# Sort stage of a graph network: rows of the first 48 edge columns by a separate path, node features loaded after the clearing

**Profile.** The page is one execution under the profiler, slowest core; times in us unless marked ns, Lnnn a source line. Parts: engine busy times, 40 slices in busy tenths (PEclk is TensorE's granted clock), DMA queues, the critical chain, the costliest instruction groups (busy, mean ns, idle before and its releaser), DMA issues. The chain is left out here.

```text
span 3087.2 us, 55760 instructions
## 1 busy us (share of the span) xinstructions
PE 2000.3 (65%) x15416; PEld 1437.8 (47%) x15416; DVE 1767.9 (57%) x3504; ACT 976.9 (32%) x3085; POOL 1576.0 (51%) x1526
## 2 busy tenths in 40 slices
PE   5340000058788888789668849995666666648997
PEld 1340000034444444467543428884666666535665
DVE  7630000035555554469459978878999998674332
ACT  1000000034444444224133420005666666312333
POOL 0877777767766666300000026626777776003554
PEclk8555555578987777789789979998999999759999
DMA  4100000046655555500011149967777777042333
GB/s 147 47 6 7 7 7 6 7 165 203 205 191 192 188 191 186 112 8 0 20 31 35 35 98 249 252 156 269 229 229 229 235 228 207 4 168 71 57 57 47
DMA packets 175335, 368.94 MB, mean 120 GB/s; under 512 B 41736, under 2 KB 104443, under 8 KB 172920
## 3 DMA queue, kind: packets, MB, share of 16 engines
q1 hardware_dynamic: 104456, 212.58, 22.3%
q0 software_dynamic: 70768, 155.01, 19.6%
HBM read 259.29 MB, written 108.16 MB: 119 GB/s over the span
## 5 line engine op out<-in xcount | busy, mean ns | idle before, releaser
L590 POOL DMA_INDIRECT g<-z_rows,dst_all x464 | 442.5, 954 | 187.2 <-issue 133.2
L346 POOL DMA_INDIRECT rec_sorted<-rec_in,row x416 | 425.7, 1023 | 201.0 <-issue 130.5
L2046 POOL DMA_INDIRECT e_g<-y_rows,dst_all x348 | 404.0, 1161 | 165.8 <-issue 97.2
L2058 ACT ACTIVATE e_ohs<-e_oh,rec 128x64 f32<-128x64 f32 x1392 | 345.0, 334 | 201.4 <-DVE e_oh L2073 198.3
L2135 PE MATMUL bank<-e_prod,e_oh 128*64 128x128 f32 x928 | 192.2, 291 | 192.5 <-DVE e_prod L2091 192.5
L773 DVE TENSOR_TENSOR acc<-acc,bank 128x129 f32 x464 | 134.5, 290 | 299.8 <-PE bank L836 212.8
L797 PE MATMUL bank<-ident,e_attr 128*128 128x128 f32 x29 | 11.0, 379 | 446.0 <-ACT e_attr L687 446.0
L836 PE MATMUL bank<-g,oh 128*64 128x129 f32 x1856 | 231.4, 338 | 98.2 <-DVE acc L773 75.1
L612 POOL DMA_INDIRECT far<-y_rows,dst_all x116 | 137.5, 1185 | 295.7 <-DVE mx_qt L1776 252.4
L746 DVE MEMSET acc<- 128x6579 f32 x1 | 5.5, 5541 | 438.2 <-issue 438.2
L836 PEld LDWEIGHTS bank<-g,oh 128*64 128x64 f32 x1856 | 114.8, 157 | 249.7 <-issue 130.2
(11 more groups left out here) (431 smaller groups left out, 5087.8 us busy)
## 6 DMA issues: line engine op xcount, KB each, us to landing
w_rows<-e_wout SPq DMA_DIRECT2D x116, 512.0 KB, 3.3
e_w<-w_rows SPq DMA_DIRECT2D x116, 512.0 KB, 4.0
mx_shf<-q_rows SPq DMA_DIRECT2D x192, 125.0 KB, 6.2
e_g<-g_rows SPq DMA_DIRECT2D x29, 512.0 KB
g_rows<-far POOLq DMA_DIRECT2D x14, 1024.0 KB, 8.3
ex_w<-in_L_ffn_W SPq DMA_DIRECT2D x16, 512.0 KB, 10.3
g<-z_rows,dst_all POOLq DMA_INDIRECT x464, 3.3
rec_sorted<-rec_in,row POOLq DMA_INDIRECT x416, 2.1
```

The source lines that it names most:

```text
L346: nc.gpsimd.indirect_dma_start(out=c.rec_dram, out_offset=bass.IndirectOffsetOnAxis(ap=row[0:n, t:t + 1], axis=0), in_=rec_in[0:n, t, :], ...
L590: nc.gpsimd.indirect_dma_start(out=slots[j % UN], out_offset=None, in_=table, in_offset=bass.IndirectOffsetOnAxis(ap=c.dst_all[:, j:j + 1] ...
L2046: nc.gpsimd.indirect_dma_start(out=g[:, u, :], out_offset=None, in_=c.y_dram, in_offset=bass.IndirectOffsetOnAxis(ap=c.dst_all[:, j:j + 1] ...
L2058: r = nc.scalar.activation(ohs[:, u % 8, d, :], oh[:, u, :], ACT.Copy, scale=flat(rec, j)[:, R_SH + 1 + d:R_SH + 2 + d])
```

**Starting point.**

| what | value |
|---|---|
| median of 3 runs | 3088.22 us (3078.27 to 3091.76) |
| the profiled execution, its own time | 3088.93 us |
| its span | 3087.2 us |
| granted TensorE clock, mean | 0.805 of full |
| first and last scatter start | 75.4 and 630.8 us |
| scatters, GpSimd busy and idle before them | 425.7 and 201.0 us (130.5 of it "issue", 70.5 the rows) |
| GpSimd busy from 210 to 620 us | 308.1 of 410 us, 322 instructions |
| VectorE, TensorE and ScalarE in that stretch | 0.0 us each |
| clearing DMAs, issue to landing | 7.7 to 38.2 us, the last issued at 40.6 us |

**Task.**

```python
# first edge layer
XF = jnp.matmul(x, filters)
msgs = edge_weight[:, None] * XF[edge_col]
out = jax.ops.segment_sum(msgs, edge_row, num_segments=N_NODES)
```

**Patch.** The first 48 columns get their ranks ten buckets to a bank: one matmul over 480 columns for the rank inside the column, one with a matrix of ones on a product `sel` (the offsets times a selector of buckets) for the offset. Five reductions over ten buckets and one over five give their maximum, and their rows are made at once. The loop over 50 buckets does the other 368 columns. The scatters wait for the first rows, and from column 48 on for the rest. The load of the node features is issued behind the clearing.

```diff
--- before.py
+++ after.py
@@ -223,6 +223,10 @@
         hi_f = sb("hi_f", [KH2, ET])
         pick_row = sb("pick_row", [P, NK, P], BF16)
         iota_tile = sb("iota_tile", [NK, ST])
+        SL, PER = 48, 10
+        ones_b = sb("ones_b", [KH2, P], BF16)
+        sel = sb("sel", [KH2, NK, SL], BF16)
+        part = sb("part", [P, NK // PER, SL])
         past = sb("past", [NK, ST])
         pos = sb("pos", [P, ET])
         posi = sb("posi", [P, ET], I32)
@@ -263,6 +267,9 @@
         s_rank = c.sem("s_rank")
         s_rank_used = c.sem("s_rank_used")
         s_pick = c.sem("s_pick")
+        s_sel = c.sem("s_sel")
+        s_soon = c.sem("s_soon")
+        s_part = c.sem("s_part")
         s_ewz = c.sem("s_ewz")
         s_ew = c.sem("s_ew")
         s_row = c.sem("s_row")
@@ -294,11 +301,10 @@
             sp.dma_start(dst_i[0:EREST, ET - 1:ET], a["dst_rest"]).then_inc(s_dst, 16)
             sp.dma_start(rec_in[:, 0:ET - 1, :], a["rec_cols"]).then_inc(s_rec, 16)
             sp.dma_start(rec_in[0:EREST, ET - 1, :], a["rec_rest"]).then_inc(s_rec, 16)
-            sp.dma_start(c.x[:, :, :], rows(a["x"])).then_inc(s_x, 16)
-
             zr = c.rec_dram.rearrange("(p s r) f -> p s (r f)", p=P, s=4)
             for s in range(4):
                 sp.dma_start(zr[:, s, :], zeros[:, :]).then_inc(s_zero, 16)
+            sp.dma_start(c.x[:, :, :], rows(a["x"])).then_inc(s_x, 16)
             for h in range(2):
                 for to, of in enumerate((0, 2, 3, 1)):
                     sp.dma_start(c.ew3[h * MUL:h * MUL + MUL, to * MUL:(to + 1) * MUL],
@@ -322,6 +328,7 @@
             nc.gpsimd.memset(rec_in[:, ET - 1, :], 0.0)
             nc.gpsimd.memset(src_i[:, ET - 1:ET], NONE).then_inc(s_const, 1)
             nc.gpsimd.memset(c.ones[:, :], 1.0)
+            nc.gpsimd.memset(ones_b[:, :], 1.0)
             nc.gpsimd.memset(c.ident[:, :], 0.0)
             nc.gpsimd.memset(c.ltri[:, :], 1.0)
             nc.gpsimd.memset(pick[:, :], 0.0).then_inc(s_const, 1)
@@ -342,6 +349,8 @@
             pool.wait_ge(s_row, 1)
 
             for t in range(ET):
+                if t == SL:
+                    pool.wait_ge(s_row, 2)
                 n = EREST if t == ET - 1 else P
                 nc.gpsimd.indirect_dma_start(
                     out=c.rec_dram, out_offset=bass.IndirectOffsetOnAxis(ap=row[0:n, t:t + 1], axis=0),
@@ -413,23 +422,38 @@
             v.scalar_tensor_tensor(out=off_hl[64:KH2, :], in0=hi_f[64:KH2, :], scalar=-256.0, in1=off[64:KH2, :],
                                    op0=ALU.mult, op1=ALU.add).then_inc(s_off, 1)
             v.tensor_scalar(off_hl[0:64, :], hi_f[0:64, :], 256.0, None, ALU.mult).then_inc(s_off, 1)
+
+            def rows_of(at):
+                link(v.tensor_scalar(posi[:, at], pos[:, at], -BIG, None, ALU.add))
+                v.tensor_scalar(lo[:, at], posi[:, at], P - 1, None, ALU.bitwise_and)
+                link(v.tensor_scalar(hi[:, at], posi[:, at], 7, None, ALU.arith_shift_right))
+                v.scalar_tensor_tensor(out=row[:, at], in0=lo[:, at], scalar=float(ST), in1=hi[:, at],
+                                       op0=ALU.mult, op1=ALU.add).then_inc(s_row, 1)
+
+            dve.wait_ge(s_pick, 2)
+            dve.wait_ge(s_off, 2)
+            v.tensor_tensor(sel[:, :, :], pick_row[0:KH2, :, 0:SL], bcast(off_hl[:, 0:SL].unsqueeze(1), [KH2, NK, SL]),
+                            ALU.mult).then_inc(s_sel, 1)
+            for q in range(NK // PER):
+                dve.wait_ge(s_soon, q + 1)
+                v.tensor_reduce(part[:, q, :], bank[q][:, 0:PER * SL].rearrange("p (b t) -> p t b", b=PER), X,
+                                ALU.max).then_inc(s_part, 1)
+            dve.wait_ge(s_part, NK // PER)
+            link(v.tensor_reduce(pos[:, 0:SL], part[:, :, :].rearrange("p q t -> p t q"), X, ALU.max))
+            rows_of(slice(0, SL))
             link(v.tensor_tensor(last[:, :], bank[6][0:NK, 0:1], tiles[0:NK, :], ALU.add))
 
             v.tensor_scalar(past[:, :], iota_tile[:, :], last[:, 0:1], None, ALU.is_ge).then_inc(s_past, 1)
-            v.memset(pos[:, :], 0.0).then_inc(s_rank_used, 1)
+            v.memset(pos[:, SL:], 0.0).then_inc(s_rank_used, 1)
             for b in range(NK):
                 dve.wait_ge(s_rank, b + 1)
                 dve.wait_ge(s_rank_used, b + 1)
-                v.tensor_tensor(pos[:, :], pos[:, :], bank[b % 2][:, 0:ET], ALU.max).then_inc(s_rank_used, 1)
+                v.tensor_tensor(pos[:, SL:], pos[:, SL:], bank[b % 2][:, SL:ET], ALU.max).then_inc(s_rank_used, 1)
             dve.wait_ge(s_rank_used, NK + 1)
             dve.wait_ge(s_bkt, 1)
             v.tensor_copy(c.bucket_of[:, :], bank[7][0:1, 0:ST])
 
-            link(v.tensor_scalar(posi[:, :], pos[:, :], -BIG, None, ALU.add))
-            v.tensor_scalar(lo[:, :], posi[:, :], P - 1, None, ALU.bitwise_and)
-            link(v.tensor_scalar(hi[:, :], posi[:, :], 7, None, ALU.arith_shift_right))
-            v.scalar_tensor_tensor(out=row[:, :], in0=lo[:, :], scalar=float(ST), in1=hi[:, :],
-                                   op0=ALU.mult, op1=ALU.add).then_inc(s_row, 1)
+            rows_of(slice(SL, ET))
 
             dve.wait_ge(s_x, 16)
             layer_norm_stats(c, dve, link, stats, varp)
@@ -498,11 +522,19 @@
             mm(bank[6][0:KH2, 0:1], ltri_2[:, :], tiles[0:NK, :], start=True, stop=True).then_inc(s_first, 1)
             pe.wait_ge(s_off, 2)
             pe.wait_ge(s_pick, 2)
+            pe.wait_ge(s_sel, 1)
+            for q in range(NK // PER):
+                at = slice(q * PER, (q + 1) * PER)
+                to = bank[q][:, 0:PER * SL].rearrange("p (b t) -> p b t", b=PER)
+                mm(to, ltri_b[:, :], inb[:, at, 0:SL], start=True, stop=False)
+                mm(to, ones_b[:, :], sel[:, at, :], start=False, stop=True).then_inc(s_soon, 1)
             for b in range(NK):
-                if b >= 2:
+                if b < 2:
+                    pe.wait_ge(s_part, b + 1)
+                else:
                     pe.wait_ge(s_rank_used, b)
-                mm(bank[b % 2][:, 0:ET], ltri_b[:, :], inb[:, b, :], start=True, stop=False)
-                mm(bank[b % 2][:, 0:ET], pick_row[0:KH2, b, :], off_hl[:, :], start=False, stop=True).then_inc(s_rank, 1)
+                mm(bank[b % 2][:, SL:ET], ltri_b[:, :], inb[:, b, SL:], start=True, stop=False)
+                mm(bank[b % 2][:, SL:ET], pick_row[0:KH2, b, :], off_hl[:, SL:], start=False, stop=True).then_inc(s_rank, 1)
             pe.wait_ge(s_past, 1)
             mm(bank[7][0:1, 0:ST], c.ones[0:NK, 0:1], past[:, :], start=True, stop=True).then_inc(s_bkt, 1)
```

**After the run.** Run time went down by 0.6%.

| | median us | runs |
|---|---|---|
| before | 3077.82 (3047.0 to 3094.21) | 20 |
| after | 3053.99 (3047.43 to 3066.87) | 20 |

The ratio is 0.994, 95% interval [0.9919, 0.9961]: 18.5 us less by the ratio, 12 to 25 us by its interval, and 23.8 us between the medians. The kernel before, timed again beside it, came out lower than the 3088 us of its first three runs. The profiled execution after took 3065.09 us, near the top of its 20 runs; its span is 3063.4 us and its mean granted clock 0.819.

A forecast was written before the change was run, and what follows sets the result against it. The prediction took a serial chain to bound the stretch: VectorE's counting and ranks, then 416 GpSimd scatters. 3088 - 29.7 (earlier first scatter) + 1 (rank additions beside scatters) = 3059 us, 3048 to 3071 in 8 of 10 cases.

The forecast's parts named there:

- The main cause: Sort stage: whatever brings the first of 416 chained GpSimd scatters forward moves all that follows; 29.7 us gained.
- The length of the short way: Sort stage, ready offsets to first scatter: product, matmuls, maxima, short operations and scatter start take 9.6 us together.
- The other columns' rows: Sort stage: ranks of the columns after the first 48 ready near 80 us, long before scatter 48 at 106.
- The order of the loads: Start of kernel: with node features behind, the clearing lands near 27 us; without that move the gain is 4 us less.
- Scatters beside the rank additions: Sort stage: rank additions, one operand in PSUM, run beside 26 scatters; a cost of 1 us was taken.
- the strongest way to no gain: Sort stage: rank additions hold every scatter beside them, doubling 27; 34 us lost, 3092 us; no separate chance given.
- The two long stalls: Sort stage: scatters stall beside long VectorE operations on two SBUF operands, 7.03 us beside one of 6.83; these remain.
- The price that was not in the sum: Stages behind the scatters: all was to move with the first scatter; the sum held no cost there.
- the earlier start: Sort stage: first scatter near 45.7 instead of 75.4 us, 29.7 us gained.

**Why the prediction held, and which of its steps did not.**

The change makes the row numbers of the first 48 edge columns in a short way of their own, and 3059 us were forecast, 29 us under the 3088 of before. Measured were 3054 us, against 3077.8 for the kernel before beside it: 23.8 us less by the medians, 18.5 by the ratio (12 to 25). That the time came within 5 us of the forecast is in part luck: the gain was 5 to 10 us smaller than forecast, and the kernel before came out 10 us lower. The main cause is the one forecast: GpSimd's chain of 416 scatters, most of them 1.26 us apart, starts 31.1 us earlier (44.4 instead of 75.4 us) and is no longer than before (555.2 and 555.4 us), and the first edge layer waits for its end. With all the work of the change in, but the scatters waiting for all rows, the first scatter started at 80.8 us and the kernel took 3092.2 us, 34 to 38 us more than the changed one for 36.4 us of later start.

- **The length of the short way.** From the ready offsets to the first scatter 9.6 us were summed, 8.8 came. The product of selector and offsets was taken as at most 2.6 us by a float32 product of two SBUF operands, and 1.41 us were measured for 2,400 bf16 elements. The matmuls into five banks (4.2, where five times the 0.8 it names is 4.0; measured 4.15 us), the small operations behind them (1.3 and 1.3) and the start of the scatter (0.9 and 0.9) were right. Another 0.4 us came from outside the sum: the offsets were ready at 35.6 us and not at 36.0.
- **The other columns' rows.** Forecast near 80 us, long before scatter 48 needs them; 79.1 us, and that scatter started at 105.6 with no wait. Right.
- **The order of the loads.** The node features are now loaded behind the clearing of the table, which was to land near 27 us; it landed at 26.9. It was said that without this move the gain would be 4 us less. That was too small: with the old order the first scatter waited until 53.4 us for the clearing, 9.0 us later. The landing was read off the slice at which the bulk of the traffic ended (49 us), and the last of it lands at 53.1 us. The forecast of the time did not hang on this, since the move was in. The move alone is worth nothing (ratio 1.0001, first scatter 75.4 us).
- **Scatters beside the rank additions.** VectorE's 50 additions over the other columns now run beside the first scatters. 1 us was taken for that, and the strongest way to no gain was that they hold every scatter back (34 us). The scatters keep 1.26 us from start to start beside them, but for one step of 1.67: nearly nothing. The two long stalls beside VectorE's 6.83 us operations stayed, 6.96 and 6.55 us.
- **The price that was not in the sum.** The forecast let everything behind the scatters stay as it was. It did not: the loop of the first edge layer, whose code is the same, takes 22.68 instead of 22.18 us a round at the low clock, because VectorE's program has twelve more instructions ahead of it. Twelve idle memsets added to the kernel before give the same 22.68 us; ten matmuls added to TensorE's program leave 22.18. Were all 27 inner rounds low-clock ones, that would be 13 us; in the traces 9 to 13 are with the longer round and 11 to 20 without. At about the same granted clock the layer takes 636.9 us with the ten matmuls (0.85) and 650.4 with the memsets (0.84). At equal mean clock of the whole kernel the price is about 8 us with the memsets and 10 us with the scatters waiting for all rows, both estimates. In the times as they are some of it is paid back: the kernels with the longer round were granted 0.814 to 0.819 of the clock in the mean, the kernel before 0.812. What is left is uncertain, as the four kernels with the longer round show (us, later or slower with a plus; the price is the time less the start):

| kernel | first scatter | time by medians | time by ratio (interval) | price |
|---|---|---|---|---|
| the change | -31.1 | -23.8 | -18.5 (-25 to -12) | 7 or 13 |
| the short way with the old order of loads | -22.0 | -16.9 | -19 (-29 to -9) | 5 or 3 |
| the change, scatters wait for all rows | +5.4 | +10.8 | +15 (+6 to +25) | 5 or 10 |
| before, with twelve memsets | +0.4 | +5.4 | +2 (-7 to +10) | 5 or 1 |

The longer round is shown; the size of its price in the whole kernel is an estimate, some 5 to 10 us.

So the mechanism held, the earlier start was undersized by 1.4 us (31.1 against 29.7), and the price of the twelve further instructions of VectorE, which the sum put at nothing, was missed. Still open: why twelve more instructions for VectorE cost this, and at which count they do not. No run varied the count. The Trainium skill (Advanced Engine Details and Errata, ISA Cache) tells of an instruction cache of two lines of 256 instructions each; no run here shows whether the twelve moved a boundary of it into the loop.

**What to carry to other kernels.**

Where one engine works through a long list and the next stage waits for its end, hand it the first part as soon as it can start: here 48 of 416 rows for 8.8 us of work bought 31 us, and the rest was ready long before it was needed. Look at every other thing the first item waits for, since it becomes the limit at once: here a clearing queued behind a slow load, worth 0 us before and 9 us of start after. And when a change adds instructions ahead of a loop that it does not touch, compare that loop's round at equal clock before and after: by the time of the whole kernel the price can hide in the clock.

**What the runs showed of the hardware.**

- A loop's round changed by 2% (22.18 to 22.68 us at a granted clock of 0.77) with twelve more instructions in VectorE's program ahead of it; with the twelve memsets alone the round is the same 22.68 us. The wait shows as "issue" idle time of VectorE (69.2 and 78.3 us over the stage) and as TensorE's wait for VectorE (75.1 and 97.0 us).
- The spread of a kernel's times can be its clock. Before: 0.796 to 0.830 and 3103 to 3055 us in 31 runs, correlation -0.93. In the four kernels with the longer round it is narrower: 0.814 to 0.824 and 3047 to 3067 us in 20 runs of the changed kernel, 0.811 to 0.820 and 3079 to 3090 us in 10 with the memsets; with the ten matmuls it is as wide as before (0.798 to 0.827, 3065 to 3098 us). The fastest runs of before and after, of 20 each, are the same, 3047 us. That the longer wait of TensorE is what evens the clock out is not shown.
- The load of the node features, 125 partitions, runs at 120 GB/s with the DMA engines 0.3 busy, and the clearing, 128 partitions, at 420 GB/s. The Trainium skill (DMA: Bandwidth & Descriptors, Why a DMA increments its semaphore by 16 and not by 1) says that such a transfer is spread over the largest number of engines up to 16 that divides the outer dimension of both its sides, which for 125 is 5 of 16. The trace agrees, with 0.3 of the busy share and of the rate.
- A scatter that starts beside VectorE's operation on two SBUF operands ends only 0.8 us after that operation (6.96 us beside one of 6.83, which started 0.7 us earlier), and beside additions with one operand in PSUM it takes 0.96 us as ever. The Trainium skill (SBUF — State Buffer, SBUF: two separate sides) says that VectorE and GpSimd share a port pair that one of them holds for a whole instruction, VectorE when it has two inputs in SBUF and the GpSimd operation reads SBUF too; both traces agree.
